# ViT block on one core: output weights taken out of the values, softmax on half the heads of two tiles, and p times v on four 64x64 quarters

## The chip, the cores and the metric

The kernel runs on one core of one Trainium2 chip. The metric is the device time of one execution in microseconds (us), the median of several. TensorE (PE, with its weight loads as PEld), VectorE (DVE), ScalarE (ACT), GpSimd (POOL) and SyncE (SP, which issues nearly all DMAs) each run their own instructions in the order in which they are written, and meet at semaphores.

## What is computed

The input is 64 images of 3x224x224. A patch embedding turns each into 196 places (14x14) of 128 features; an attention layer and a mixture-of-experts layer follow, each with a residual:

```python
h = einsum('bsk,ek->bse', patches(x), w) + b          # 64 x 196 x 128, k = 768
z = layernorm(h)
q, k, v = z @ Wq.T, z @ Wk.T, z @ Wv.T                 # 8 heads of 64
scores = einsum('qbhd,kbhd->qkbh', q, k) / 8; masked where key > query
h = h + (softmax(scores) @ v) @ Wo.T
h = h + experts(layernorm(h))                         # top 2 of 11 partitions, 6 experts, 341 hidden
```

The attention is called with the batch in the place of the sequence: for each of the 196 places, the 64 images attend to each other, causally. So one place has 64 queries, 64 keys and 8 heads, and 64x64 scores per head.

## The kernel before

The first stage makes everything up to the second layernorm; the expert stage, from about 752 us on, does the rest, and the change does not touch it. Places are taken in tiles of two (128 rows: place a = 0 or 1, times 64 images), and tiles in duos of two (e = 0 or 1): 49 duos. The stage is a software pipeline written out by hand. `step(n)` is called on every engine for n from -3 to 50 and holds, in an order written by hand, the scores and softmax of duo n, the embedding of duo n+2 (`emb`; patches are packed and turned one duo earlier), the queries and keys of duo n+1 (`key`), p times v of duo n-1 (`prev`), and the second layernorm's transposes of duo n-2 (`last`). Everything is unrolled.

TensorE in one step, in its order, with the lines of the profile: `scores` (L840: 32 float32 matmuls of 64x64 by 64, four quarters of the array in turn), `mix` (L863: 16 float32 matmuls of 128x64 weights by 128 columns), `values` (L827 to L829: 12 fp32r matmuls of 512 columns), `turn_z` (L789), `project` (L779: 6 float32 matmuls for each tile), `turn_x` (L766), `turn_z2` (L798), `turn_p` (L848), the other `project`, `keys` (L721 to L723: 24 fp32r matmuls of 256 columns), `turn_p`, `turn_x`. A float32 matmul shows as two records, a transpose or an fp32r matmul as one; each has a weight load of its own.

The values are not v but v times the output weights of a head pair (`vw`, from the fused weights `vo_hi`, `vo_lo` that `fuse_weights` makes at the start). They are four full banks per duo. `take_vw` on ScalarE copies six half banks (L572) and `move_vw` on VectorE the other two (L1093). `mix` then gives the attention output itself in `y_ps`.

VectorE in one step: `apply_mask` (L1080) twice, `maximum` (L1086) twice, `add_attention` (L1108) and its statistics (L1130), `finish_z2` (L1045), `sum_and_invert` (L1098, L1100), the low part of z (L1137), the second `sum_and_invert`, `move_vw`, `add_bias` and statistics (L1115, L1150), L1159, `pack` (L1057), and `finish_z` (L1034 to L1045). In duos 36 and later it also sums a row of places (`sum_row`, L1171). ScalarE makes the exponentials (L600), moves PSUM to SBUF (L563, L572, L582, L604), and makes the guess of 1/sqrt (`guess_rstd`, L556, L558). GpSimd subtracts the maximum (`shift`, L478) and multiplies by 1/sum (`divide`, L485). SyncE issues the image loads, half a strip of 14x2 places at a time.

At the start TensorE runs 18 dummy matmuls of 512 columns (L734) while the first images load.

Of the kernel before, what the change touches and what calls it, by code (L numbers as in the profile page):

```python
# [19 lines left out]
P = 128  # L20
# [11 lines left out]
D = 128  # L32
# [114 lines left out]
def build(nc, x, tok_w, tok_b, wq, wkv, wo, router_w, w1, b1, w2, b2, part_w, out):  # L147
    h1_dram = nc.dram_tensor("h1_dram", (IMAGES, PLACES, D), F32, kind="Internal").ap()
    ctx = ExitStack()
    with ctx:  # L150
# [35 lines left out]
        vw = sb("vw", [P, 2, 2, PAIRS, D], at=one)  # L186
# [5 lines left out]
        vo_hi = sb("vo_hi", [P, 2, PAIRS, D], F32R, at=one)  # L192
        vo_lo = sb("vo_lo", [P, 2, PAIRS, D], F32R, at=one)
# [4 lines left out]
        zT_hi = sb("zT_hi", [P, 2, P], F32R, at=one)  # L198
        zT_lo = sb("zT_lo", [P, 2, P], F32R, at=one)
        qk = sb("qk", [P, 2, PAIRS, 2, P], at=one)  # L200
# [46 lines left out]
        xT_ps = bank[0:2]  # L247
        kq_ps = bank[0:4]
        vw_ps = [bank[2:4], bank[0:2]]
        z_ps, z2_ps, t_ps = bank[4], bank[5], bank[6]  # L250
        y_ps, h_ps = bank[7][:, 0:2 * D], bank[7][:, 2 * D:4 * D]
# [17 lines left out]
        vw_ready, vw_done, vw_moved = sem("vw_ready"), sem("vw_done"), sem("vw_moved")  # L269
# [3 lines left out]
        pT_ready, pT_done, pv_ready, h1_done = sem("pT_ready"), sem("pT_done"), sem("pv_ready"), sem("h1_done")  # L273
# [257 lines left out]
        def _(act):  # L531
# [9 lines left out]
            def take_weights():  # L541

                for k, scale in enumerate((DH ** -0.5, 1.0)):
                    act.wait_ge(prep_pe, 4 + k)
                    act.activation(qk_hi[:, k, :, :], bank[5 + k][:, :].rearrange("p (t e) -> p t e", e=D),
                                   ACT.Copy, scale=scale).then_inc(prep_hi, 1)
                for q in range(2):
                    act.wait_ge(prep_pe, 6 + q)
                    act.activation(vo_hi[:, q, :, :], bank[3 - q][:, :].rearrange("p (t f) -> p t f", f=D),
                                   ACT.Copy).then_inc(prep_hi, 1)  # L550
# [9 lines left out]
            def take_x(m, e, h):  # L560
                act.wait_ge(xT_ready, m.count(4, 2 * e + h + 1))
                until(act, proj_ready, m.count(2, e - 1))
                act.activation(xT[:, e, 3 * h:3 * h + 3, :], xT_ps[h][:, 0:3 * P].rearrange("p (k t) -> p k t", t=P),  # L563
                               ACT.Copy).then_inc(xT_done, 1)

            def take_vw(n, e, q):

                act.wait_ge(vw_ready, n.count(4, (q + 3) if e == 0 else (q + 1)))
                if q == 0:
                    until(act, pv_ready, n.count(2, e - 1))  # L570
                for a in range(2 if e == 1 else 1):
                    act.activation(vw[q * IMAGES:(q + 1) * IMAGES, e, a, :, :],  # L572
                                   vw_ps[e][q][a * IMAGES:(a + 1) * IMAGES, :].rearrange("p (t f) -> p t f", f=D),
                                   ACT.Copy).then_inc(vw_done, 1)

            def take_kq(m, i):

                act.wait_ge(kq_ready, m.count(4, i + 1))
                if i == 0:
                    until(act, s_ready, m.count(1, 0))  # L580
                t = i // 2 * 2
                act.activation(qk[:, i % 2, t:t + 2, :, :],  # L582
                               kq_ps[i][:, :].rearrange("p (t e k) -> p t e k", e=2, k=P),
                               ACT.Copy).then_inc(kq_done, 1)

            def take_z(m):
                act.wait_ge(zT_ready, m.count(1, 1))
                act.activation(zT_hi[:, :, :], z_ps[:, 0:2 * P].rearrange("p (a t) -> p a t", t=P),
# [19 lines left out]
            def step(n):  # L608
                emb, key, prev, last = n.plus(2), n.plus(1), n.plus(-1), n.plus(-2)
                if emb.real():  # L610
                    take_x(emb, 0, 0)
                    take_x(emb, 0, 1)
                if n.real():
                    take_vw(n, 1, 0)
                    exponent(n, 0)
                    take_vw(n, 1, 1)
# [7 lines left out]
                if key.first():  # L624
                    take_z(key)
                    take_weights()
                if n.real():
                    take_vw(n, 0, 0)
                    take_vw(n, 0, 1)
# [4 lines left out]
                if key.real():  # L634
                    for i in range(PAIRS):
                        take_kq(key, i)
                if emb.real() or prev.real():
                    guess_rstd(n)
                if n.real():
# [79 lines left out]
        def _(pe):  # L719
# [13 lines left out]
            for i in range(18):  # L733
# [3 lines left out]
            def fuse_weights():  # L737

                pe.wait_ge(attn_w_in, 4 * 16)
                for t in range(PAIRS):  # L740
                    mm = pe.transpose(bank[2][:, t * P:(t + 1) * P], wo_raw[:, t * P:(t + 1) * P], ident[:, :])
                mm.then_inc(prep_pe, 1)
                for k, raw in enumerate((wq_raw, wk_raw)):
                    for t in range(PAIRS):
                        mm = pe.transpose(bank[5 + k][:, t * P:(t + 1) * P], raw[:, t, :], ident[:, :])
                    mm.then_inc(prep_pe, 1)
                pe.wait_ge(prep_lo, 1)
                for q in range(2):
                    for t in range(PAIRS):
                        r = slice(q * DH, (q + 1) * DH)  # L750
                        mm = pe.matmul(bank[3 - q][:, t * P:(t + 1) * P], wv_raw[r, t, :], woT[r, t, :],
                                       start=True, stop=True)
                    mm.then_inc(prep_pe, 1)
                pe.wait_ge(prep_lo, 3)

            def turn_x(m, e, h):

                pe.wait_ge(packed, m.count(4, 2 * e + h + 1))
                until(pe, xT_done, m.count(4, 2 * e + h - 1))
                if e == 0:  # L760
                    until(pe, kq_done, m.count(4, h - 7))
                elif m.plus(-2).real():
                    pe.wait_ge(vw_done, m.count(6, 2 * h - 10))
                for k in range(3):
                    row = (3 * h + k) * ROWS8
                    mm = pe.transpose(xT_ps[h][:, k * P:(k + 1) * P],  # L766
# [34 lines left out]
            def keys(m, i):  # L801
# [3 lines left out]
                if i == 2 and m.first():  # L805
                    pe.wait_ge(prep_lo, 5)
                if m.plus(-1).real():
                    if i < 2:
                        pe.wait_ge(vw_done, m.count(6, 2 * i - 4))
                    else:  # L810
                        pe.wait_ge(vw_done, m.count(6, i - 3))
                        pe.wait_ge(vw_moved, m.count(2, i - 3))
                for j in range(2):
                    t = i // 2 * 2 + j
                    mm = mm3(kq_ps[i][:, j * 2 * P:(j + 1) * 2 * P], qk_hi[:, i % 2, t, :], qk_lo[:, i % 2, t, :],
                             zT_hi[:, :, :].rearrange("p a t -> p (a t)"), zT_lo[:, :, :].rearrange("p a t -> p (a t)"),
# [3 lines left out]
            def values(n, e, q):  # L820

                if e == 0:
                    pe.wait_ge(kq_done, n.count(4, q + 3))
                elif n.plus(2).real():
                    pe.wait_ge(xT_done, n.count(4, q + 9))
                o, vo = vw_ps[e][q], (vo_hi[:, q, :, :], vo_lo[:, q, :, :])
                pe.matmul(o[:, :], zT_hi[:, e, :], vo[0], start=True, stop=False)  # L827
                pe.matmul(o[:, :], zT_hi[:, e, :], vo[1], start=False, stop=False)  # L828
                pe.matmul(o[:, :], zT_lo[:, e, :], vo[0], start=False, stop=True).then_inc(vw_ready, 1)  # L829

            def scores(n):
                pe.wait_ge(kq_done, n.count(4, 4))
                until(pe, z2T_done, n.count(2, -4))
                for e in range(2):
                    for t in range(PAIRS):
                        for r in range(2):
                            for a in range(2):
                                rows, s = slice(r * DH, (r + 1) * DH), slice(a * IMAGES, (a + 1) * IMAGES)
                                k = (e * PAIRS + t) * IMAGES
                                mm = pe.matmul(s_ps[s, r, k:k + IMAGES], qk[rows, 0, t, e, s], qk[rows, 1, t, e, s],  # L840
# [3 lines left out]
            def turn_p(m, e):  # L844
                pe.wait_ge(p_ready, m.count(2, e + 1))
                until(pe, pT_done, m.count(2, e))
                for t in range(PAIRS):
# [3 lines left out]
            def mix(m, e):  # L851

                pe.wait_ge(pT_done, m.count(2, e + 1))
                if e == 0:
                    pe.wait_ge(vw_done, m.count(6, 6))
                    pe.wait_ge(vw_moved, m.count(2, 2))
# [3 lines left out]
                for t in range(PAIRS):  # L860
                    for a in range(2):
                        s = slice(a * IMAGES, (a + 1) * IMAGES)
                        mm = pe.matmul(y_ps[s, e * D:(e + 1) * D], pT[:, e, t, s], vw[:, e, a, t, :],  # L863
                                       start=(t == 0), stop=(t == PAIRS - 1))
                mm.then_inc(pv_ready, 1)

            def step(n):
# [3 lines left out]
                if prev.real():  # L871
                    mix(prev, 0)
                    mix(prev, 1)
                if n.real():
                    for e in (1, 0):
                        for q in range(2):
                            values(n, e, q)
                if key.real() and not key.first():
                    turn_z(key)
                if emb.real():  # L880
                    project(emb, 0)
                    turn_x(emb, 1, 0)
                    turn_x(emb, 1, 1)
                if last.real():
                    turn_z2(last)
                if n.real():
                    turn_p(n, 0)
                if emb.real():
                    project(emb, 1)
                if key.first():  # L890
                    turn_z(key)
                    fuse_weights()
                if key.real():
                    for i in range(PAIRS):
                        keys(key, i)
                if n.real():
# [479 lines left out]
```

## Time and profile before

| | |
|---|---|
| median of 3 runs | 1060.48 us (1058.97 to 1061.4) |
| the profiled execution | 1060.21 us, of which the span of the trace is 1058.5 us |
| TensorE matmul, weight load | busy 97%, 89% of the span |
| VectorE, ScalarE, GpSimd | busy 78%, 73%, 22% |
| first stage, routing, expert stage | to about 724, to 752, to 1058.5 us |

Busy time is time in which an engine has an instruction under way. Matmul records overlap, so the cost of a matmul is read from the distance between starts, which the chain of work shows as the length of its pieces.

### The profile page before, as it was taken

What the parts mean: (1) busy time and instruction counts of PE and PEld (TensorE: products, weight loads), DVE (VectorE), ACT (ScalarE), POOL (GpSimd) and SP (SyncE); (2) the same over time, 40 slices, a digit from 0 to 9 for tenths busy, and PEclk for the clock granted to TensorE, in tenths of its full rate; (3) what the DMA queues carried; (4) which work ended last, traced back from release to release, by engine and by line L of the source; (5) the groups of instructions that cost most, each with busy time, mean ns of one, the idle gap of its engine ahead of it and who ended that gap; (6) DMA issues with size and microseconds to landing.
All of it is one profiled execution on the core that took longest, in us unless ns stands there. A gap on an engine that the chain in (4) does not pass through costs nothing.

```text
span 1058.5 us, 29152 instructions
## 1 busy us (share of the span) xinstructions
PE 1026.3 (97%) x10511; PEld 941.5 (89%) x10511; DVE 823.6 (78%) x2325; ACT 778.0 (73%) x1624; POOL 229.3 (22%) x255
## 2 busy tenths in 40 slices
PE   8899999999999999999999999996699999999998
PEld 4799999999989999999999999985699999999997
DVE  0677877787777778877877888877588888888887
ACT  1577777777777787777777777776488888888885
POOL 2132222333222233332222333224000000000000
PEclk9999999999999999999999999999699999999999
DMA  9870725435260707070625340000011111111111
GB/s 185 162 116 21 106 43 82 67 62 86 42 107 16 116 12 116 12 116 21 105 42 82 59 68 12 12 6 17 16 35 43 47 46 46 46 41 37 43 46 48
DMA packets 114642, 63.09 MB, mean 60 GB/s; under 512 B 90939, under 2 KB 114264, under 8 KB 114520
## 3 DMA queue, kind: packets, MB, share of 16 engines
q1 hardware_dynamic: 114232, 60.98, 31.8%
q8 instruction: 79, 1.29, 0.5%
q10 hardware_dynamic: 288, 0.46, 0.2%
q14 instruction: 43, 0.35, 0.1%
HBM read 48.58 MB, written 12.85 MB: 58 GB/s over the span
## 4 chain that ended last, share of the span: by engine, by line
PE 92%; DVE 4%; ACT 1%; issue 1%; POOL 1%; DMA 0%; DVEq 0%; ACTq 0%
PE bank L779 12%; PE bank L721 10%; PE bank L723 10%; PE bank L722 10%; PE bank L863 8%; PE bank L766 5%; PE bank L827 5%; PE s_ps L840 5%; PE bank L848 4%; PE bank L968 4%; PE bank L828 4%; PE bank L829 4%; PE s_ps L723 2%; PE s_ps L721 2%; PE s_ps L722 2%; PE bank L734 2%
## 5 line engine op out<-in xcount | busy, mean ns | idle before, releaser
L572 ACT ACTIVATE vw<-bank 64x512 f32<-64x512 f32 x294 | 173.6, 591 | 135.3 <-PE bank L829 130.5
L672 ACT ACTIVATE g<-bank,b_col 128x392 f32<-128x392 f32 x256 | 150.8, 589 | 54.1 <-PE bank L723 45.0
L478 POOL TENSOR_TENSOR sm<-sm,smax 128x512 f32<-128x512 f32 x98 | 100.3, 1045 | 400.5 <-DVE smax L1086 400.5
L1273 DVE TENSOR_TENSOR g_lo<-g,g_hi 128x392 fp32r<-128x392 f32 x192 | 108.6, 565 | 54.8 <-ACT g_hi L680 52.2
L779 PE MATMUL bank<-twT,xT 128*128 128x128 f32 x1176 | 147.8, 275 | 1.2 <-ACT xT L563 1.2
L779 PEld LDWEIGHTS bank<-twT,xT 128*128 128x128 f32 x1176 | 138.9, 192 | 2.2 <-ACT xT L563 1.5
L582 ACT ACTIVATE qk<-bank 128x512 f32<-128x512 f32 x196 | 117.2, 598 | 26.5 <-PE bank L723 4.7
L485 POOL TENSOR_TENSOR pe_<-pe_,sinv 128x512 f32<-128x512 f32 x98 | 102.3, 1044 | 119.6 <-DVE sinv L1100 119.6
L721 PE MATMUL bank<-zT_hi,qk_hi 128*128 128x256 f32 x392 | 114.8, 293 | 0.0
L723 PE MATMUL bank<-zT_lo,qk_hi 128*128 128x256 f32 x392 | 110.7, 282 | 0.0
L722 PE MATMUL bank<-zT_hi,qk_lo 128*128 128x256 f32 x392 | 110.6, 282 | 0.0
L721 PE MATMUL bank<-zp_hi,w_hi 128*128 128x392 f32 x256 | 109.4, 427 | 0.0
L563 ACT ACTIVATE xT<-bank 128x384 f32<-128x384 f32 x196 | 85.1, 488 | 24.3 <-PE bank L766 21.7
L863 PE MATMUL bank<-vw,pT 128*64 128x128 f32 x1568 | 97.8, 278 | 0.0
L863 PEld LDWEIGHTS bank<-vw,pT 128*64 128x64 f32 x1568 | 85.8, 138 | 3.4 <-issue 0.2
L723 PE MATMUL bank<-zp_lo,w_hi 128*128 128x392 f32 x256 | 88.5, 346 | 0.0
L722 PE MATMUL bank<-zp_hi,w_lo 128*128 128x392 f32 x256 | 87.8, 343 | 0.0
L1045 DVE TENSOR_SCALAR z<-h,moments,rstd 128x128 f32<-128x128 f32 x196 | 85.6, 477 | 2.0 <-DVE rstd L1040 0.3
L827 PE MATMUL bank<-vo_hi,zT_hi 128*128 128x512 f32 x196 | 82.6, 422 | 0.0
L766 PE MATMUL bank<-ident,patch 128*128 128x128 f32 x588 | 80.4, 273 | 2.0 <-DVE patch L1057 1.5
L828 PE MATMUL bank<-vo_lo,zT_hi 128*128 128x512 f32 x196 | 77.7, 396 | 0.7 <-issue 0.7
L1098 DVE TENSOR_REDUCE ssum<-pe_ 128x8 f32<-128x512 f32 x98 | 67.1, 685 | 14.3 <-ACT pe_ L600 9.7
(152 smaller groups left out, 2311.3 us busy)
## 6 DMA issues: line engine op xcount, KB each, us to landing
xbuf<-in_x SPq DMA_DIRECT2D x84, 448.0 KB, 10.2
h_dram<-h SPq DMA_DIRECT2D x98, 64.0 KB, 2.1
h_in<-h_dram SPq DMA_DIRECT2D x64, 98.0 KB
out<-o_sb SPq DMA_DIRECT2D x64, 98.0 KB
w_raw<-in_L_ffn_W SPq DMA_DIRECT2D x2, 511.5 KB
w_raw<-in_L_ffn_W SPq DMA_DIRECT2D x2, 448.0 KB
tw_raw<-in_L_tok_w ACTq DMA_DIRECT2D x1, 384.0 KB, 3.4
wq_raw<-in_L_attn_Wq SPq DMA_DIRECT2D x1, 256.0 KB, 8.9
```

Source lines behind the costliest of these rows:

```text
L572: act.activation(vw[q * IMAGES:(q + 1) * IMAGES, e, a, :, :], vw_ps[e][q][a * IMAGES:(a + 1) * IMAGES, :].rearrange("p (t f) -> p t f", f= ...
L582: act.activation(qk[:, i % 2, t:t + 2, :, :], kq_ps[i][:, :].rearrange("p (t e k) -> p t e k", e=2, k=P), ACT.Copy).then_inc(kq_done, 1)
L672: act.activation(g[:, ring(j, s, halves, 4), :], bank[ring(j, s, halves, 3)][:, 0:PT], ACT.Gelu, bias=b1_col[:, t:t + 1]).then_inc(gelu_do ...
L721: pe.matmul(o, a_hi, b_hi, start=start, stop=False)
L722: pe.matmul(o, a_lo, b_hi, start=False, stop=False)
L723: return pe.matmul(o, a_hi, b_lo, start=False, stop=stop)
L766: mm = pe.transpose(xT_ps[h][:, k * P:(k + 1) * P], patch[:, e, row:row + ROWS8, :].rearrange("p r c -> p (r c)"), ident[:, :])
L779: mm = pe.matmul(h_ps[:, e * D:(e + 1) * D], xT[:, e, k, :], twT[:, k, :], start=(k == 0), stop=(k == KT - 1))
L827: pe.matmul(o[:, :], zT_hi[:, e, :], vo[0], start=True, stop=False)
L828: pe.matmul(o[:, :], zT_hi[:, e, :], vo[1], start=False, stop=False)
L863: mm = pe.matmul(y_ps[s, e * D:(e + 1) * D], pT[:, e, t, s], vw[:, e, a, t, :], start=(t == 0), stop=(t == PAIRS - 1))
L1273: dve.tensor_tensor(g_lo[:, b, :], g[:, b, :], g_hi[:, b, :].bitcast(F32), ALU.subtract).then_inc(g_ready, 1)
```

## The change

The fused weights go. `values` now makes plain v: one bank for each place a, with the two tiles e on the partitions, so 6 matmuls of 512 columns for a duo in place of 12. The layouts of `zT`, `qk` and the scores change so that a softmax half is four heads of both tiles rather than eight heads of one, and a transposed p has (tile, key) on its partitions. `mix` becomes 32 float32 matmuls of 64x64 by 64 columns that go round the four quarters of the array, right behind `scores`. Its result, o transposed, is copied by ScalarE (`take_o`), and a new `attend` multiplies it by the output weights, 8 float32 matmuls of 128x128 by 128 columns. `add_attention` on VectorE now waits for `attend`. `finish_z2` moves from the early part of the next step to the end of this one, `guess_rstd` goes between the second and third `take_kq`, `turn_x` of the second tile goes ahead of both `project`, and the transposes of the weights, of which there are now no products, go ahead of the second duo's `project`. The dummy matmuls are 16.

```diff
-        xT_ps = bank[0:2]
+        xT_ps = [bank[0:2], bank[2:4]]
-        vw_ps = [bank[2:4], bank[0:2]]
+        v_ps, o_ps = bank[0:2], bank[2:4]
...
-            def take_vw(n, e, q):
-                act.wait_ge(vw_ready, n.count(4, (q + 3) if e == 0 else (q + 1)))
...
+            def take_v(n, a):
+                act.wait_ge(v_ready, n.count(2, a + 1))
+                if a == 0:
+                    until(act, pv_ready, n.count(1, 0))
+                act.activation(v[:, a, :, :], v_ps[a][:, :].rearrange("p (h f) -> p h f", f=DH),
+                               ACT.Copy).then_inc(v_done, 1)
+            def take_o(m, e):
+                act.wait_ge(pv_ready, m.count(1, 1))
+                until(act, att_ready, m.count(2, e - 1))
+                act.activation(oT[:, e, :, :], o_ps[e][:, :].rearrange("p (t q) -> p t q", q=P),
+                               ACT.Copy).then_inc(oT_done, 1)
...
+                if prev.real():
+                    take_o(prev, 0)
+                    take_o(prev, 1)
                 if n.real():
-                    take_vw(n, 1, 0)
+                    take_v(n, 0)
+                    take_v(n, 1)
                     exponent(n, 0)
-                    take_vw(n, 1, 1)
...
-            for i in range(18):
+            for i in range(16):
...
+            def values(n, a):
...
+                pe.matmul(o, hi, w_hi, start=True, stop=False)
+                pe.matmul(o, hi, w_lo, start=False, stop=False)
+                pe.matmul(o, lo, w_hi, start=False, stop=True).then_inc(v_ready, 1)
...
+            def mix(m):
+                pe.wait_ge(pT_done, m.count(2, 2))
+                pe.wait_ge(v_done, m.count(2, 2))
+                until(pe, oT_done, m.count(2, 0))
+                for t in range(PAIRS):
+                    for a in range(2):
+                        for e in range(2):
+                            for r in range(2):
...
+                                mm = pe.matmul(o_ps[e][r * DH:(r + 1) * DH, t * P + a * IMAGES:t * P + (a + 1) * IMAGES],
+                                               v[keys, a, 2 * t + r, :], pT[keys, t // 2, t % 2 * 2 + r, s],
+                                               start=True, stop=True)
+                mm.then_inc(pv_ready, 1)
+            def attend(m, e):
+                pe.wait_ge(oT_done, m.count(2, e + 1))
...
                 for t in range(PAIRS):
+                    mm = pe.matmul(y_ps[:, e * D:(e + 1) * D], oT[:, e, t, :], woT[:, t, :],
+                                   start=(t == 0), stop=(t == PAIRS - 1))
+                mm.then_inc(att_ready, 1)
...
                 if prev.real():
-                    mix(prev, 0)
-                    mix(prev, 1)
+                    mix(prev)
                 if n.real():
-                    for e in (1, 0):
-                        for q in range(2):
-                            values(n, e, q)
+                    values(n, 0)
+                    values(n, 1)
                 if key.real() and not key.first():
                     turn_z(key)
+                if prev.real():
+                    attend(prev, 0)
+                    attend(prev, 1)
+                if emb.real():
+                    turn_x(emb, 1, 0)
+                    turn_x(emb, 1, 1)
+                if key.first():
+                    turn_weights()
+                if last.real():
+                    turn_z2(last)
                 if emb.real():
                     project(emb, 0)
-                    turn_x(emb, 1, 0)
-                    turn_x(emb, 1, 1)
-                if last.real():
-                    turn_z2(last)
+                    project(emb, 1)
                 if n.real():
                     turn_p(n, 0)
-                if emb.real():
-                    project(emb, 1)
...
             def add_attention(m, e):
+                dve.wait_ge(att_ready, m.count(2, 2))
                 if e == 0:
-                    dve.wait_ge(pv_ready, m.count(2, 2))
```

VectorE's order in a step is now: both `apply_mask`, both `maximum`, both `add_attention`, both `sum_and_invert`, the low part of z, the statistics, `add_bias` and statistics, L1159's work, `pack`, `finish_z`, `finish_z2`. For the first duo `pack` goes ahead of `add_bias`, and `take_wo` (the copy of the turned output weights) comes before the second duo's `pack`. `move_vw` is gone.

## Rows read from the trace of the kernel before

**Rows 1.** The page: the span, and each engine's busy time, share and instructions.
```profile
span 1058.5 us, 29152 instructions
PE 1026.3 (97%) x10511; PEld 941.5 (89%) x10511; DVE 823.6 (78%) x2325; ACT 778.0 (73%) x1624; POOL 229.3 (22%) x255
```
**Rows 2.** The chain that ended last, whole span, at `scores`: start us, length us, what.
```profile
55.70 1.09 PE s_ps L840 x64
...
325.19 1.09 PE s_ps L840 x64
...
579.82 1.09 PE s_ps L840 x64
...
695.12 1.09 PE s_ps L840 x64
...
722.20 1.16 PE s_ps L840 x64
```
**Rows 3.** The same chain in the duo that starts at 325.19.
```profile
326.28 1.90 PE bank L863 x32
328.18 0.43 PE bank L827
...
330.94 0.23 PE bank L829
...
331.39 1.34 PE bank L779 x12
...
335.38 0.12 PE bank L721
...
338.24 0.44 PE bank L848 x4
```
**Rows 4.** Timeline of that duo, other engines: start us, us from first to last.
```profile
326.02 0.60 DVE L1045 TENSOR_SCALAR z<-h,moments,rstd 128x128 f32<-128x128 f32 x2 [0.27 <-DVE rstd L1040]
326.53 1.28 DVE L1080 TENSOR_TENSOR sm<-s_ps,mask 128x512 f32<-128x512 f32 x2
...
328.49 2.05 POOL L478 TENSOR_TENSOR sm<-sm,smax 128x512 f32<-128x512 f32 x2 [8.23 <-DVE smax L1086]
...
329.71 1.17 DVE L1045 TENSOR_SCALAR z<-h,moments,rstd 128x128 f32<-128x128 f32 x2
...
330.88 1.21 ACT L572 ACTIVATE vw<-bank 64x512 f32<-64x512 f32 x2
...
336.13 2.75 ACT L582 ACTIVATE qk<-bank 128x512 f32<-128x512 f32 x4
```
**Rows 5.** Stretches: length; busy (records) of each engine; clock; DMA share; GB/s.
```profile
56.00:70.00 14.00, 14.00 (x191) 12.95 (x186) 10.21 (x33) 10.33 (x22) 4.14 (x4) 1.00 1.20 184
70.00:325.00 255.00, 254.31 (x3232) 236.32 (x3224) 203.32 (x611) 192.00 (x414) 74.44 (x72) 1.00 0.41 66
325.00:339.00 14.00, 14.00 (x181) 13.05 (x180) 11.26 (x34) 10.58 (x23) 4.14 (x4) 1.00 0.05 12
```
**Rows 6.** Timeline of TensorE near 315.7 us; the brackets hold the idle time before.
```profile
315.72 0.39 PE L828 MATMUL bank<-vo_lo,zT_hi 128*128 128x512 f32 x1 [0.69 <-issue]
```
**Rows 7.** DMA queue of instructions: whole span, then 312 to 314 us.
```profile
q8 instruction: 79, 1.29, 0.5%
q8 instruction: 1, 0.02, 4.5%
```
**Rows 8.** Timeline of the start: `pack`, the first `turn_x`, the first `scores`.
```profile
21.08 1.17 DVE L1057 COPY patch<-xbuf 128x384 f32<-128x384 f32 x4 [21.08 <-DMA xbuf<-in_x]
...
23.02 0.82 PE L766 MATMUL bank<-ident,patch 128*128 128x128 f32 x6
...
42.38 1.16 PE L840 MATMUL s_ps<-qk 64*64 64x64 f32 x64
```
**Rows 9.** Timeline of VectorE: a row sum, and one instruction in the drain.
```profile
595.34 1.08 DVE L1171 TENSOR_REDUCE zpart<-z2T 128x64 f32<-128x896 f32 x1
...
734.30 2.27 DVE L1037 SCALAR_TENSOR_TENSOR newt<-newt,guess 128x2 f32<-128x2 f32 x1
```

More of the change, by code:

```diff
@@ L634, in step @@
                 if key.real():
-                    for i in range(PAIRS):
-                        take_kq(key, i)
+                    take_kq(key, 0)
+                    take_kq(key, 1)
                 if emb.real() or prev.real():
                     guess_rstd(n)
+                if key.real():
+                    take_kq(key, 2)
+                    take_kq(key, 3)
                 if n.real():
@@ L740, in fuse_weights, with turn_wo @@
+            def turn_wo():
                 for t in range(PAIRS):
-                    mm = pe.transpose(bank[2][:, t * P:(t + 1) * P], wo_raw[:, t * P:(t + 1) * P], ident[:, :])
+                    mm = pe.transpose(t_ps[:, t * P:(t + 1) * P], wo_raw[:, t * P:(t + 1) * P], ident[:, :])
                 mm.then_inc(prep_pe, 1)
[L743 to L746, printed above, removed]
@@ L804, in keys @@
                     pe.wait_ge(zT_lo_done, m.count(1, 1))
[L805 to L812, printed above, removed]
+                if i == 0 and m.first():
+                    pe.wait_ge(prep_lo, 2)
+                if i < 2 and m.plus(-1).real():
+                    pe.wait_ge(v_done, m.count(2, i - 1))
                 for j in range(2):
@@ L815, in keys @@
                     mm = mm3(kq_ps[i][:, j * 2 * P:(j + 1) * 2 * P], qk_hi[:, i % 2, t, :], qk_lo[:, i % 2, t, :],
-                             zT_hi[:, :, :].rearrange("p a t -> p (a t)"), zT_lo[:, :, :].rearrange("p a t -> p (a t)"),
+                             zT_hi[:, :, :, :].rearrange("p a e k -> p (a e k)"),
+                             zT_lo[:, :, :, :].rearrange("p a e k -> p (a e k)"),
                              True, True)
                 mm.then_inc(kq_ready, 1)
[L820 to L829, printed above, removed]
+            def values(n, a):
+                if n.plus(2).real():
+                    pe.wait_ge(xT_done, n.count(4, a + 9))
+                if n.first():
+                    pe.wait_ge(prep_lo, 3)
+                o = v_ps[a][:, :]
+                hi, lo = (zT[:, a, :, :].rearrange("p e k -> p (e k)") for zT in (zT_hi, zT_lo))
+                w_hi, w_lo = (w[:, :, :].rearrange("p t f -> p (t f)") for w in (wv_hi, wv_lo))
+                pe.matmul(o, hi, w_hi, start=True, stop=False)
+                pe.matmul(o, hi, w_lo, start=False, stop=False)
+                pe.matmul(o, lo, w_hi, start=False, stop=True).then_inc(v_ready, 1)
             def scores(n):
@@ L895, in step @@
                         keys(key, i)
+                if key.first():
+                    turn_wo()
                 if n.real():
@@ L1130, in step @@
                         dve.bn_stats(stats[:, 1, e, :], h1[:, prev.k % 2, e, :]).then_inc(stats_done[1], 1)
-                if n.plus(-2).real():
-                    finish_z2(n.plus(-2))
-                if n.real():
-                    sum_and_invert(n, 0)
-                if key.real():
-                    dve.wait_ge(zT_done, key.count(1, 1))
-                    dve.tensor_tensor(zT_lo[:, :, :], z_ps[:, 0:2 * P].rearrange("p (a t) -> p a t", t=P),
-                                      zT_hi[:, :, :].bitcast(F32), ALU.subtract).then_inc(zT_lo_done, 1)
-                if key.first():
-                    split_weights()
-                if n.real():
-                    sum_and_invert(n, 1)
-                    move_vw(n, 0)
-                    move_vw(n, 1)
+                if emb.first():
+                    for e in range(2):
+                        for h in range(HALVES):
+                            pack(n.plus(3), e, h)
                 if emb.real():
@@ L1150, in step @@
                         dve.bn_stats(stats[:, 0, e, :], h0[:, emb.tile(e) % HALF_W, :]).then_inc(stats_done[0], 1)
+                if key.first():
+                    take_wo()
                 if emb.real():
@@ L1161, in step @@
                     mom.then_inc(moments_done, 1)
-                if n.plus(3).real():
+                if n.plus(3).real() and not emb.first():
                     for e in range(2):
@@ L1166, in step @@
                 finish_z(n.plus(1))
+                if prev.real():
+                    finish_z2(prev)
             def sum_row(c):
```

135 lines of the change are left out of this document (58 added, 77 removed).

## The prediction

> **What bounds the kernel now.** The first page lines show TensorE busy for 97% of the span and no other engine above 78% [rows 1]; the chain says more. In it the duos of the first stage follow each other at equal distance: from 55.70 to 579.82 us are 37 duos, 14.17 us each, or 14.14 without one pause of 0.69 us [rows 2, 6]; the next 8 take 14.41 (579.82 to 695.12), the last two 27.1 together. Inside a duo the chain runs through TensorE's own instructions end to end [rows 3], at full clock [rows 5]. So a duo costs what TensorE's pieces add up to. The other engines have room, VectorE least: 11.26 us busy of 14.00 [rows 5]. I read the page, the chain, the chain and timeline of one duo, the waits, and then the places where the distance differs: the start, the one pause, the row sums and the drain.
>
> **TensorE's sum for a duo.** `values`: 12 matmuls are one start of 0.43 and 11 of 0.23, 2.99 us in all (328.18 to 331.17); six are 0.43 + 5 x 0.23 = 1.59. Saved: 1.40. `mix`: 1.90 [rows 3]. The new one has 32 float32 matmuls, 64 records, on 64x64 quarters with 64 columns, as `scores` has, in the same round of quarters: 1.09 [rows 2]. Saved: 0.81. Below it can't be expected to fall, and above I bound it by the old 1.90. `attend`: the nearest row is `project`, the same shape, 6 matmuls in 1.34 [rows 3], so 8 take 1.79. Net: -1.40 - 0.81 + 1.79 = -0.42; a duo of 13.73. In the row of `scores` 64 records start in 1.09 us, 17 ns apart.
> The Trainium skill (TensorE: Matmul & The Clock Gate, Part 1, "Wait — 56ns, not 53.3ns?") says that starts never come closer than about 25 ns however few the columns. By that `mix` would take 64 x 25 ns = 1.60 and the duo 14.24, no gain; the trace has 17 ns and does not agree, so I don't take it for the sum.
>
> **Are the new waits covered?** I walk the duo from the start of `scores` = 0. `mix` ends at 2.18, `values` at 3.77, `turn_z` at 3.99, `attend` at 5.78, `turn_x` and `turn_z2` at 6.66, both `project` at 9.34, `turn_p` at 9.78, `keys` at 12.64, `turn_p` at 13.08, `turn_x` at 13.73. A result of TensorE is seen by others some 0.2 later.
> ScalarE: `take_o` can run at 2.38, two of 0.60 each (half of the pair of L572, which has the same 512 columns [rows 4]), done at 3.58; `attend` asks at 3.99 and 4.88. `values` between `mix` and `attend` is the work that hides the copies; without it the wait would be 0.8. ScalarE's busy time falls from 10.58 [rows 5] by six half-bank copies and gains four full ones of the same length, 9.4. The tight spot is the end: keys' third bank is ready at 12.1, its fourth at 12.84; with the guess between the second and third copy they run at 12.34 and 12.94 and end at 13.54, where `scores` asks at 13.73 (the four copies took 2.75 [rows 4]). 0.2 to spare.
> VectorE: mask and maximum from 1.23 to 3.7 [rows 4], then idle until `attend` is seen at 5.95, 2.25 us of new waiting; queued behind it are both sums, so `divide`, so `turn_p`. By the same row durations sum and 1/sum end at 7.3, the first `divide` at 8.4 (a half of L478's kind of 1.04), and `turn_p` asks at 9.34: covered by 0.9. Busy: 11.26 - 1.42 (the gone `move_vw`) - 0.57 = 9.27; the 0.57 is `finish_z2`, which takes 1.17 under GpSimd's `shift` where the same instructions in `finish_z` take 0.60 [rows 4], and moves to where GpSimd is idle. 9.27 + 2.25 = 11.5 of 13.73. Its order ends at 14.3, and the next mask asks at 14.97: 0.7 to spare. So TensorE stays the bound: 37 duos x 0.42 = 15.5 us.
>
> **The row sums.** Eight duos have 14.41 since L1171's 1.08 [rows 9] delays the mask, and with it `turn_p`. In the new order the mask is late by 0.4, but VectorE then waits for `attend` anyway, and the delay is gone. Saved: 8 x (0.27 + 0.42) = 5.5. The duos at 695.12 and after are shorter of TensorE work and wait on others; I give them 0.9 together.
>
> **Start.** Patches are packed from 21.08, but `turn_x` comes at 23.02 [rows 8], when the dummies end. Two of these fewer (0.86 each) start it at 21.5. Packing the second duo ahead of `add_bias` and turning the weights early shorten the next steps; against that stands `take_wo` ahead of `pack` and of the statistics: it is done at about 37.7, so moments, guess and the third and fourth copy of the keys come after it, and the first `scores` at about 39.7 instead of 42.38 [rows 8]. Saved: 2.7. The first duo has no `mix` and no `attend`, so it loses 14.14 - 1.90 before and 13.73 - 2.88 after; with its softmax chain (turned p not before 7.1) it takes 11.45 instead of 13.3: 1.8.
> **Drain.** `attend` and two copies come behind the last `mix`, about 1.5 us more; but VectorE is held there while GpSimd splits weights (an instruction on 128x2 elements takes 2.27 [rows 9]), which hides them, and `finish_z2` comes earlier: 0.8 saved.
>
> **Sum of the work.** 15.5 + 5.5 + 0.9 + 2.7 + 1.8 + 0.8 = 27.2 us.
>
> **The supply of instructions.** The pause of 0.69 before a `values` matmul [rows 6] has no releaser: TensorE waited for nothing. The instruction queue brought one packet just before, which took 4.5% x 16 x 2 us = 1.44 us, while image loads filled the DMA engines [rows 7] (a share above 1, as in the loaded stretch from 56 to 70 us [rows 5]). 79 packets for 21,022 records of TensorE [rows 1, 7] are one for about 266 records, and 1.29 MB / 79 is 16 KB each. I read the pause as such a packet that came after the records in hand were used up. Before, the densest 256 are the 192 of `scores` and `mix` in 2.99 plus 64 in about 3.3 around them: 6.3 us. After, `scores` and `mix` are 128 + 128 records in 2.18 us. A duo has 361 + 84 = 445 records in 13.73: 256 take 7.9 on the mean instead of 10.0. Loads are under way in 0.41 / 1.20 = a third of the time [rows 5], 16 duos of 48. Bounds: nothing (no further pause), and 2.1 us in each of the 16, 34 us, if the packets had as little to spare as the one that paused. If spare times were spread evenly over 6 us, windows 2.1 us shorter make a packet late by 2.1^2 / 12 = 0.37 on the mean, 1.74 packets a duo, 0.64 x 16 = 10 us. I take 10.
> The Trainium skill (Runtime: NRT & Kernel Launch, Instruction fetch mechanics) says that instructions come in blocks of 16 KiB, 256 of them, the next fetched while the current one runs, and calls that mostly hidden. The packet size in the trace agrees; by "hidden" the term would be 0 and the time 1033.
>
> **Forecast.** 1060.2 - 27.2 + 10 = 1043 us, against the profiled execution's own 1060.21, which is the median of the runs within 0.3.
>
> **Rivals.**
> *Supply hidden.* Only the work counts: 1060.2 - 27.2 = 1033. For it: one pause in 48 duos before. Against: that pause, and twice the density. 0.28.
> *Forecast*, with 3 to 16 us of pauses: 1036 to 1049. 0.42.
> *Supply starves the bursts.* Each duo under a load pauses for its packet at the burst. From 27.2 / 16 = 1.7 us per such duo it is no gain, beyond that slower; at the bound of 2.1 us it is 1067. 0.16, of which 0.05 slower: this is the case of the other sign.
> *Quarters of p times v don't stream as the scores do.* Their operands lie otherwise; at the old 1.90 they cost 0.81 x 48 = 39 more: 1072 without pauses. From 1.46 us for `mix` the forecast is no gain. Against: `scores`, same tile, same order. 0.05. By the 25 ns of the Trainium skill (TensorE: Matmul & The Clock Gate, same section) it would be this rival, with 1.60 in the place of 1.46.
> *Another engine becomes the bound.* If moments come later than 11.9, or the copies of keys take 0.3 more, ScalarE delays `scores`: 0.5 per duo is 24 us, 1057 without pauses beside it, 1067 with. For it: 0.2 to spare; against: the walk. 0.09.
>
> **Numbers.** A difference under 0.2% can't be told from none. Faster: 0.28 + 0.42 + 0.09 + 0.02 + 0.05 = 0.86; same 0.03; slower 0.05 + 0.03 + 0.03 = 0.11. The range from 1031 (the hidden case and 2 us of errors in start and drain) to 1058 (25 us of pauses, or half of another engine's delay) leaves out about 0.08 + 0.03 + 0.03 above and 0.04 below.
>
> **What the profile after would show.** `scores` and `mix` of 64 records each in 1.09; `values` 1.59; 16 records of `attend` in 1.79; distances between `scores` of 13.73 in duos without image loads, and up to some us more, with idle time of TensorE put down to issue, during them. No duo longer for the row sums. First `scores` near 39.7. VectorE waiting 2 us for TensorE ahead of `add_attention`. I am wrong if the idle time of TensorE names ScalarE's L582 or GpSimd's `divide`, if quiet duos differ from 13.73 by more than 0.2, or if pauses come without loads.

## The result, and where the time went

| | median us | runs | ratio to before, 95% interval |
|---|---|---|---|
| before | 1061.48 (1058.97 to 1062.23) | 10 | |
| changed | 1056.79 (1050.39 to 1059.56) | 10 | 0.9947 [0.9932, 0.9962] |

The change makes the kernel faster by 0.5%, not by the 1.6% forecast. 1056.79 lies inside the stated range, but the gain of about 5 us is less than a third of the forecast 17. The runs also spread over 9 us, where those of before spread over 3. The profiled execution took 1058.13 us, 1056.3 of it the span; its differences are taken from the span of before, 1058.5.

The page of the changed kernel, to set beside [rows 1]:
```profile
span 1056.3 us, 32848 instructions
PE 1003.6 (95%) x12553; PEld 942.1 (89%) x12553; DVE 717.6 (68%) x2226; ACT 708.1 (67%) x1525; POOL 227.2 (22%) x255
```
All busy times have fallen, VectorE's by 106 us, and TensorE is busy for 23 us less in a span only 2 us shorter: it now waits. The chain at `scores` (start, length), to set beside [rows 2], shows where:
```profile
51.32 1.09 PE s_ps L840 x64
...
181.67 1.09 PE s_ps L840 x64
195.24 1.09 PE s_ps L840 x64
...
403.66 1.09 PE s_ps L840 x64
423.07 1.09 PE s_ps L840 x64
...
691.70 1.09 PE s_ps L840 x64
...
718.78 1.16 PE s_ps L840 x64
```
A quiet duo takes 13.57 us (181.67 to 195.24), but the one at 403.66 takes 19.41. The 45 duos from 51.32 to 691.70 took 640.38, where 45 x 13.57 is 610.65. So 29.7 us went into single long duos. The same 45 took 639.42 before (55.70 to 695.12 [rows 2]).

The chain inside the quiet duo, to set beside [rows 3]:
```profile
182.76 0.93 PE bank L863 x64
183.69 0.43 PE bank L827
...
185.05 0.23 PE bank L829
...
185.50 1.79 PE bank L876 x16
...
188.16 2.68 PE bank L780 x24
```
`mix` (L863), with twice the records, takes 0.93 instead of 1.90. `values` takes 1.59 (183.69 to 185.28), `attend` (L876) 1.79. Every piece adds up without a wait.

What TensorE waited for from 56 to 690 us (who, total, times, longest):
```profile
PE bank L863 <- issue: 10.2, 7, 4.0
PE s_ps L790 <- issue: 2.8, 1, 2.8
PE bank L876 <- issue: 2.8, 1, 2.8
PE bank L780 <- issue: 2.3, 2, 1.3
PE s_ps L799 <- issue: 2.0, 1, 2.0
PE bank L829 <- issue: 0.7, 1, 0.7
```
All of it, 20.8 us, is "issue": no engine and no image is named, and the waits stand at six different places. The longest one in the timeline of TensorE, then the instruction queue from 406 to 408 us, and the stretches around it (columns as in [rows 5]):
```profile
404.57 0.99 PE L863 MATMUL bank<-pT,v 64*64 64x64 f32 x55
409.58 0.35 PE L863 MATMUL bank<-pT,v 64*64 64x64 f32 x9 [4.02 <-issue]
...
412.60 2.51 PE L876 MATMUL bank<-woT,oT 128*128 128x128 f32 x16
```
```profile
q8 instruction: 1, 0.02, 4.5%
```
```profile
398.00:404.00 6.00, 6.00 (x76) 5.83 (x77) 4.45 (x22) 3.99 (x10) 1.19 (x2) 1.00 1.01 169
404.00:412.00 8.00, 3.98 (x122) 3.34 (x115) 2.48 (x4) 2.14 (x5) 2.04 (x2) 0.90 1.20 178
```
TensorE stops after 55 of the 64 records of `mix`, in mid-burst, waits 4.02 us and goes on. Image loads fill the DMA engines (share 1.20), and one packet of instructions arrives during the wait. Number all of TensorE's records in the trace from 0 in order of their starts (matmuls, weight loads and its other instructions). Between 50 and 690 us eleven pauses have more than 1 us between two starts, and the last record ahead of each is number 960, 1216, 2752, 4032, 7616, 9152, 10432, 12224, 14016, 16832 and 18624. Each is 192 more than a multiple of 256, and so is the number at the one pause of before [rows 6], 7616. They lie on one grid of blocks of 256 instructions, whatever the instruction there does. The packets of the instruction queue fit this in time: the one in this wait ended at 407.76, 1.8 us before TensorE went on, and in each of the eleven pauses a packet had ended 1.2 to 1.8 us before TensorE went on (1.8 at [rows 6]).
The blocks on this grid also show how fast instructions are used up. The shortest between 50 and 690 us took 6.3 us before and takes 2.5 now. But a short block is not needed for a pause: the blocks that ended in one had taken 2.8 to 7.1 us, three of them about 7, as the block did that ended at the pause of before (7.2).
The Trainium skill (Runtime: NRT & Kernel Launch, Instruction fetch mechanics) has blocks of 256 instructions, the next fetched while one runs. The trace agrees with the 256; that the crossing is mostly hidden holds for the kernel before (one pause), and does not hold for the changed one under its image loads.

A pause can cost more than its idle time. `scores` at 403.66 to 423.07 is 5.84 over a quiet duo, with 4.02 of idle: the granted clock, 1.00 before, is 0.90 over the stretch to 412 us, and right behind the pause matmuls of 512 columns started 0.43 us apart instead of 0.23 (half speed, 1.2 GHz). This followed three of the eleven pauses, as these stretches show (columns as in [rows 5]; the clock comes behind the five engines):
```profile
116.00:121.00 5.00, 4.30 (x24) 4.21 (x24) 0.75 (x4) 0.45 (x2) 1.40 (x2) 0.66 0.84 129
410.00:414.00 4.00, 4.00 (x16) 3.37 (x17) 0.00 (x0) 3.26 (x7) 0.00 (x0) 0.57 1.19 173
557.00:561.00 4.00, 4.00 (x24) 4.00 (x22) 2.30 (x8) 1.12 (x4) 2.04 (x2) 0.57 1.20 176
```
The idle times ahead of the three were 2.0, 4.0 and 2.8 us; behind another of 2.8 (at 613 us) the clock stayed at 1.00. So of the 29.7 us, 20.8 are idle and at most 5.1 are the half clock (0.34 x 5 + 0.43 x 4 + 0.43 x 4). The other 4 were not taken apart: the duo of the pause of 0.97 at 67.6 us, for one, is 1.28 longer at full clock, and some duos without a listed wait are 0.2 to 0.5 longer.

### The profile page after: what moved, and what is told of

Read it like the earlier page. It is cut to its first block, busy times and chain, and to the rows that moved or that the text cites. A ratio compares the mean times of both kernels' runs of the same rounds, so it can differ in the third digit from the quotient of the medians.

```text
span 1056.3 us, 32848 instructions
## 1 busy us (share of the span) xinstructions
PE 1003.6 (95%) x12553; PEld 942.1 (89%) x12553; DVE 717.6 (68%) x2226; ACT 708.1 (67%) x1525; POOL 227.2 (22%) x255
## 4 chain that ended last, share of the span: by engine, by line
PE 92%; issue 2%; DVE 2%; DMA 1%; ACT 1%; SPq 1%; POOL 0%; DVEq 0%; ACTq 0%
PE bank L780 12%; PE bank L729 10%; PE bank L731 10%; PE bank L730 10%; PE bank L876 9%; PE bank L767 6%; PE s_ps L840 5%; PE bank L863 5%; PE bank L850 4%; PE bank L985 4%; PE bank L827 3%; PE s_ps L731 2%; PE s_ps L729 2%; PE s_ps L730 2%; PE bank L829 2%
## 5 line engine op out<-in xcount | busy, mean ns | idle before, releaser
L780 PE MATMUL bank<-twT,xT 128*128 128x128 f32 x1176 | 143.4, 279 | 3.6 <-issue 2.3
L609 ACT ACTIVATE pT<-bank 128x512 f32<-128x512 f32 x98 | 58.4, 596 | 126.6 <-PE bank L850 126.6
L587 ACT ACTIVATE qk<-bank 128x512 f32<-128x512 f32 x196 | 113.3, 594 | 14.4 <-PE bank L731 3.6
L1118 DVE TENSOR_TENSOR h<-bank,h 128x128 f32<-128x128 f32 x98 | 23.9, 287 | 119.6 <-PE bank L876 119.6
L578 ACT ACTIVATE oT<-bank 128x512 f32<-128x512 f32 x98 | 53.3, 595 | 75.4 <-PE bank L863 75.4
L876 PE MATMUL bank<-woT,oT 128*128 128x128 f32 x784 | 98.1, 279 | 3.5 <-issue 2.8
L876 PEld LDWEIGHTS bank<-woT,oT 128*128 128x128 f32 x784 | 93.8, 196 | 3.8 <-issue 2.9
L1097 DVE TENSOR_TENSOR sm<-s_ps,mask 128x512 f32<-128x512 f32 x98 | 63.0, 684 | 35.0 <-PE s_ps L840 35.0
L729 PEld LDWEIGHTS bank<-zT_hi,qk_hi 128*128 128x128 f32 x392 | 75.6, 193 | 1.6 <-DVE zT_lo L1145 1.2
```

The source lines that it names most:

```text
L587: act.activation(qk[:, i % 2, t:t + 2, :, :, :].rearrange("p t a e k -> p t (a e k)"), kq_ps[i][:, :].rearrange("p (t x) -> p t x", x=2 * ...
L729: pe.matmul(o, a_hi, b_hi, start=start, stop=False)
L780: mm = pe.matmul(h_ps[:, e * D:(e + 1) * D], xT[:, e, k, :], twT[:, k, :], start=(k == 0), stop=(k == KT - 1))
L876: mm = pe.matmul(y_ps[:, e * D:(e + 1) * D], oT[:, e, t, :], woT[:, t, :], start=(t == 0), stop=(t == PAIRS - 1))
```

## The experiments

Ratios are to the kernel before, timed beside each (1060.95 us for experiments 1 to 4, 1060.87 for 5 and 6, 1061.08 for 7 to 10).

**1. The changed kernel with small image loads.**
```diff
+                rows = PATCH if isinstance(r, int) and r == 0 else 1
                 for c in range(CHANNELS):
-                    eng.dma_start(xbuf[a * IMAGES:(a + 1) * IMAGES, half, c * PATCH:(c + 1) * PATCH, :],
-                                  src[:, c, :, :]).then_inc(x_in[half], 16)
+                    eng.dma_start(xbuf[a * IMAGES:(a + 1) * IMAGES, half, c * PATCH:c * PATCH + rows, :],
+                                  src[:, c, 0:rows, :]).then_inc(x_in[half], 16)
```
This leaves out 15 of 16 rows of each patch of strips 1 to 6, so those are computed from stale data.

> The changed kernel, but the image loads of strips 1 to 6 fetch 1 row of 16 (same number of DMAs and waits), so most patches are stale and the output is not the reference's. Theory 1 (TensorE pauses because blocks of instructions come late while image loads fill the DMA engines): TensorE's issue pauses of 1 to 4 us vanish, duos are 13.57 us throughout, time 1056.8 - 29 = about 1028 (1026 to 1032). Theory 2 (scores and mix take up instructions faster than the queue can bring them, loads or not): most pauses stay, time above 1045. Theory 3 (the pauses have another cause, a wait that the profile does not name): no change, 1050 to 1059.

1028.46 us (1027.89 to 1028.77), ratio 0.9692 [0.9677, 0.9707]. From 50 to 690 us TensorE waited 0.5 us for issue. Theory 1 holds; the other two are out. But for these 0.5 us the pauses need the image loads.

**2. The kernel before with small image loads** (the same edit).

> The kernel before with the same cut of the image loads of strips 1 to 6 to 1 row of 16; the output is not the reference's. Theory 1: it loses only its one pause of 0.7 us, time 1059 to 1061. If image loads slowed the matmuls or copies themselves (rival), it would gain several us: below 1056.

1058.66 us, ratio 0.9976 [0.9967, 0.9986], 2.3 us below its reference and 0.3 under the lower end of what was expected. The loads cost the old kernel little, and don't slow matmuls as such. So of the 28 us between 1056.79 and 1028.46 at most some 2 belong to the loads in any other way.

**3. The changed kernel with the loads spread out.** Nothing is left out.
```diff
-                if a.k % HALF_W == HALF_W // 2 and more(a):
-                    sp.wait_ge(packed, a.count(4, 2))
-                    load_x(sp, next_strip(a), 0)
...
+                w, r = n.k % HALF_W, n.k // HALF_W + 1
+                pieces = n.k >= 0 and r < GRID // 2 and w != 3
+                half, at = (0, w) if w < 3 else (1, w - 4)
...
+                if pieces:
...
+                    sp.wait_ge(s_ready, n.count(1, 1))
+                    load_piece(sp, r, half, 2 * at)
                 if n.plus(-1).real():
                     save_h1(n.plus(-1))
+                if pieces:
+                    load_piece(sp, r, half, 2 * at + 1)
```


> The changed kernel with all its image loads, but each half strip's six DMAs go out two per duo over three duos, one behind the scores and one behind the save of h1, instead of six in a row. Nothing is left out. Theory 1: a block of instructions finds at most one or two DMAs ahead of it, so most of the 29 us of pauses go: 1030 to 1038. Theory 2: pauses stay, above 1045. A rival cost: SyncE now waits for the scores ahead of each load, which could delay the saves of h1; then VectorE waits at add_attention and duos exceed 13.6.

1029.70 us (1029.02 to 1031.33), ratio 0.9711 [0.9697, 0.9725]: within 1.2 us of the time without the loads, and just under what was expected. TensorE's waits from 50 to 690 us:
```profile
PE bank L860 <- POOL pe_ L498: 2.3, 1, 2.3
PE bank L873 <- issue: 1.9, 3, 1.3
PE s_ps L850 <- ACT qk L597: 0.2, 1, 0.2
```
The same bytes, 1.9 us of issue waits instead of 20.8 (the first row belongs to a duo of the drain). The rival cost of the later saves of h1 did not appear: quiet duos have 13.57. So what hurts is not the sum of the loads but how they are issued, six in a row. The edit also ties each load to a point of the duo (one goes out right behind the scores), and no run tells the smaller number from the new place.

**4. The changed kernel with `mix` apart from `scores`.**
```diff
-                if prev.real():
-                    mix(prev)
                 if n.real():
                     values(n, 0)
+                if prev.real():
+                    mix(prev)
+                if n.real():
                     values(n, 1)
...
+                if last.real():
+                    turn_z2(last)
                 if prev.real():
                     attend(prev, 0)
```


> The changed kernel with one of the two values products between scores and mix (order: scores, values 0, mix, values 1, turn_z, turn_z2, attend). Same instructions, loads as they are. The densest 256 instructions take 3.0 us instead of 2.0. If the density of that burst sets the pauses, they fall from 29 to some 15 to 20 us and quiet duos stay near 13.6 to 13.75: 1043 to 1052. If only the number of blocks asked for during loads counts, the pauses stay near 29 and the time at 1055 to 1062.

1069.52 us, ratio 1.0073 [1.0055, 1.0091]: slower than the changed kernel by 13. Its chain in a quiet duo:
```profile
184.65 1.09 PE bank L863 x64
185.74 0.43 PE bank L827
...
189.52 2.89 PE bank L780 x24
```
A quiet duo is 14.15 (182.66 to 196.81), 0.58 more: `mix` 0.16, a second first start of `values` 0.20, and 0.21 within `project`. That is 28 us in 48 duos. The issue waits from 50 to 690 us came to 10.6 us instead of 20.8, so in the one profile of each kernel the thinner burst comes with half the waits, but this was bought with 28 us of work. Its pauses are on the same grid. The expectation missed the price of the order: its quiet duo was 13.6 to 13.75, its time 1043 to 1052. Why `project` takes 0.21 more was not found.
The Trainium skill (TensorEngine Tiling (Array Packing), Key Properties) says that a change of the tiling mode drains the array. The trace fits it: `mix` takes 0.93 right behind `scores`, on the same 64x64 quarters, and 1.09 behind `values`, 0.16 more.

**5 and 6. The kernel before with the scores computed twice, with and without image loads.**
```diff
-                for e in range(2):
+                for e in (0, 1, 0, 1):
```


> The kernel before, with each duo's scores computed twice into the same place: 64 more records of matmul and 64 of weight load right behind the scores, nothing of the change. The work costs 49 x 0.93 = 46 us. If dense blocks of instructions under image loads are what pauses TensorE, this kernel, whose mix is the old one, now pauses too, by some 15 to 30 us beyond that: 1120 to 1137. If the pauses belong to something else in the change (take_o, attend, the new orders), it pauses no more than before: 1105 to 1109.

> The same with the image loads of strips 1 to 6 cut to 1 row of 16, so the output is not the reference's. Both theories: no pauses, 1058.7 + 46 = 1104 to 1106. The difference to the run before this one is the cost of the pauses.

1150.68 us (1144.26 to 1153.0), ratio 1.0821 [1.0783, 1.0859], and 1109.38 us (1109.01 to 1113.22), ratio 1.0462 [1.0437, 1.0488]. Experiment 6 leaves out rows of the images as experiment 1 does. Nothing of the change is in the two, and the loads cost the old kernel with a dense burst 41 us, more than the expected 15 to 30, where without the burst they cost 2.3. TensorE's waits from 56 to 740 us in the first:
```profile
PE bank L863 <- issue: 16.0, 8, 5.0
PE s_ps L840 <- issue: 12.4, 8, 3.9
PE bank L828 <- issue: 2.3, 1, 2.3
PE bank L779 <- issue: 1.4, 1, 1.4
```
In the second, 2.0 us in all. The second is also 3 us above its expected 1104 to 1106: ordinary duos have 15.08, the 0.93 more that was reckoned, but some fourteen are 0.1 to 0.9 longer, so a dense burst is not quite free of delays without the loads either. The pauses of the first stand on the same grid (1472, 3008, 5056, 6592 and so on, all 192 above a multiple of 256). So neither `attend` nor the new orders are needed for pauses; more instructions in a burst and image loads together are enough.

**7. One move undone: the guess last** (on top of the spread loads).
```diff
                 if key.real():
                     take_kq(key, 0)
                     take_kq(key, 1)
-                if emb.real() or prev.real():
-                    guess_rstd(n)
-                if key.real():
                     take_kq(key, 2)
                     take_kq(key, 3)
+                if emb.real() or prev.real():
+                    guess_rstd(n)
```


> The changed kernel with spread loads and one of its moves undone: guess_rstd behind all four copies of the keys, as before the change. By the walk of a duo the mask comes 0.9 late, which VectorE's wait for attend takes up: no change, 1029 to 1031. If that wait is not slack (rival: another engine is close to bound), each duo is 0.5 to 0.9 longer: 1050 or more.

1036.62 us, ratio 0.9763 [0.9742, 0.9785]: 7 us slower than experiment 3, between the two expectations. Ordinary duos keep 13.57. The eight with a row sum have 14.13, and the last full one is 2.4 longer. TensorE's wait that is new:
```profile
PE s_ps L799 <- DVE sm L1106: 3.8, 10, 0.7
```
The late mask is not only awaited by the softmax: `turn_z` writes its bank and waits for it. I had left that reader out. So the move of the guess is what frees the row sums.

**8. Another move undone: `finish_z2` early** (on top of the spread loads).
```diff
+                if n.plus(-2).real():
+                    finish_z2(n.plus(-2))
                 if n.real():
                     sum_and_invert(n, 0)
...
-                if prev.real():
-                    finish_z2(prev)
```


> The changed kernel with spread loads and another move undone: finish_z2 of duo n-2 ahead of the sums, as before the change, instead of at the end of the step. It is then done at about 7.0 of a duo, where TensorE's turn_z2 asks at 6.4: each duo 0.5 to 0.7 longer, 1052 to 1064. If the wait were covered, 1029 to 1031.

1064.93 us, ratio 1.0035 [1.0024, 1.0046]: 0.9 above what was expected; an ordinary duo takes 14.29, 0.72 more, and the wait is the one that was named (here `turn_z2` is L809, in the trace from 50 to 690 us):
```profile
PE s_ps L809 <- DVE z L1072: 23.3, 44, 0.5
```
With `finish_z2` where it was, the change would be slower than the kernel before even with the loads spread out.

**9 and 10. Keeping the clock up in the drain and in the routing** (on top of the spread loads; in both, at the start, the third duo is packed and moments made ahead of `take_wo`; the last added line of the diff is in experiment 10 alone).
```diff
+            def keep_busy(b, times):
+                for i in range(times):
+                    pe.matmul(b[:, :], ident[:, :], mask[:, :, :].rearrange("p h k -> p (h k)"), start=True, stop=True)
...
             def turn_p(m, e):
-                pe.wait_ge(p_ready, m.count(2, e + 1))
                 until(pe, pT_done, m.count(2, e))
+                keep_busy(t_ps, {(DUOS - 2, 0): 2, (DUOS - 1, 0): 2, (DUOS - 1, 1): 1}.get((m.k, e), 0))
+                pe.wait_ge(p_ready, m.count(2, e + 1))
...
+                if prev.real() and prev.k == DUOS - 1:
+                    keep_busy(bank[0], 1)
                 if prev.real():
                     attend(prev, 0)
...
+            keep_busy(bank[5], 3)
             pe.wait_ge(route_vec, 13)
```


> The changed kernel with spread image loads, two more edits, nothing left out. In the last two duos and ahead of the last attend TensorE fills its waits with 6 dummy matmuls of 512 columns, so that its clock is not halved in the drain; at the start the third duo is packed, and moments are made, ahead of take_wo. If the drain lost its time to the halved clock (keys 0.21 apart instead of 0.12, attend 3.79 us instead of 1.79), it gains 3 to 5 us, and the start 1: 1024 to 1027. If the drain is bound by the softmax chain and by VectorE held up by GpSimd, only the start counts: 1028 to 1029.5; dummies too long for their waits would cost up to 2.

> The same with 3 more dummy matmuls while TensorE waits for the routing, ahead of the expert stage. If the half clock at the start of the expert stage (matmuls 0.32 apart until about 758 us) costs what it shows, it gains 2 to 3 us on the one before. If three are too few to lift the clock, or the routing chain is held up by them, 0 or a loss of 1.

1025.67 us (1022.23 to 1026.66), ratio 0.9659 [0.9638, 0.9679], and 1025.15 us (1022.71 to 1029.01), ratio 0.9669 [0.9647, 0.9692]. These are the two fastest versions, and their intervals overlap. In the profile of experiment 9 the first `scores` starts at 36.74 instead of 38.61 in experiment 3, and from the last `scores` to the expert stage it takes 28.5 us (686.06 to 714.57) instead of 30.7 (690.51 to 721.18). The third set of dummies, in experiment 10, did nothing measurable. In the profile they took 5.16 us at the half clock, longer than the wait they were to fill; the matmuls after them ran faster, and the two profiled spans are equal (1020.9). It stays open whether fewer would help.

## Why the prediction was right and wrong, point by point

Differences of the two profiled spans, in us saved:

| step of the prediction | forecast | measured |
|---|---|---|
| work of the 45 duos from the second on, row sums included | 21.0 | 28.8 |
| supply of instructions | -10 | -29.7 |
| start and first duo | 2.7 + 1.8 | 4.4 (55.70 to 51.32) |
| the two last full duos | 0.9 | 0.0 |
| drain and routing | 0.8 | -1.3 (29.63 to 30.94) |
| sum | 17.2 | 2.2 |

The 28.8 holds the one pause of before; without it the work saved is 28.1, and the supply cost 29.0 more than before.

**The step that failed is the supply of instructions.** The mechanism was the forecast's, read from one pause of 0.69 us, and experiments 1, 3, 5 and 6 show it: blocks of 256 instructions come late when image loads stand in front of them, and the change uses blocks up faster, with 256 instructions in the 2.0 us of `scores` and `mix`. The term was mis-sized, 10 instead of 29.7, near its bound of 34. The number of late packets came out about right: 2.1 / 6 = 0.35 of 28 packets (1.74 in each of 16 duos) are 10, and eleven pauses were over 1 us. What each one costs did not: 2.7 us (29.7 / 11) instead of 1.05 (half of 2.1). The prediction shortened every window by 2.1 us, the change of the mean of a duo, although its own lines have the densest 256 go from 6.3 to 2.18; in the trace the shortest block went from 6.3 to 2.5, and waits reached 4.0, above the 2.1 that was called the bound. And a pause was priced at its idle time, where half clock and other delays added 9 to the 20.8.
The 29.7 us are more than the 27.2 at which the rival in which the supply starves the bursts (0.16) has no gain. That 1056.79 is still a gain, and inside the range, is luck: the work came out 7 us better than forecast, an error of the other sign, and without it the time would be near 1064. That the runs spread over 9 us fits the pauses, and without loads (experiment 1) they spread over 1 us, with the loads spread out over 2.

**The work came out better.** `values` (1.59) and `attend` (1.79) were exact. `mix` was put at the 1.09 of `scores` and took 0.93, since it follows a piece of the same tiling and `scores` carries the 0.16 of the change; experiment 4 has the 1.09 back when `values` stands between. 45 x 0.16 = 7.2 us is the surplus over the forecast 21.0. The 25 ns between starts of the Trainium skill (TensorE: Matmul & The Clock Gate, Part 1), which would have had 1.60, are off further: 64 records in 0.93 us are 15 ns apart. The rival of slow quarters is out.

**The new waits were covered as walked.** VectorE waits for `attend`, 115.5 us in all; between 56 and 720 us:
```profile
DVE h L1118 <- PE bank L876: 115.5, 47, 7.8
```
That is 2.46 a duo, 2.25 forecast; pauses of TensorE are in it (the longest wait is 7.8), and in experiment 3 it is 97.6 us, 2.08 a duo. No quiet duo is longer for it, and the row sums are free, as forecast. Experiments 7 and 8 show how near this is: undoing the one move costs 7 us, the other 35.

**The start was right** to 0.1 in its sum, by luck: the first `scores` came at 38.98 (39.7 forecast), 0.7 better, and the first duo saved 1.0 instead of 1.8. Experiment 9, with packing and moments ahead of `take_wo`, gains 1.9 us there, so these did wait for `take_wo`.

**The drain was wrong.** The longer tail was to hide behind VectorE, held up by GpSimd. But the last `mix` and `attend` ran at the half clock, and the hold-up is gone: L1037, with its 2.27 us [rows 9], takes 0.17 in the new chain (there L1054). The chain after:
```profile
729.98 2.03 PE bank L863 x64
...
732.68 3.79 PE bank L876 x16
```
2.03 for `mix` instead of 0.93, and 3.79 for `attend` instead of 1.79, 3.1 us in all. With dummies ahead of them (experiment 9):
```profile
697.65 1.16 PE bank L878 x64
...
699.87 1.80 PE bank L891 x16
```
I took the durations of a full-clock stretch into one where TensorE had just been idle for 2.3 us at a time (at 713 and at 727 us), then 0.8 and 0.7.

## What to carry to other kernels

When a change makes matmuls smaller and more, count the instructions as well as the columns: here more than half a duo's worth of TensorE instructions now runs in 2 us, and 27 of the 31 us that the change can give were lost until the image loads were spread. Spreading six back-to-back DMAs over three rounds gave them back, at no cost that shows in a quiet duo. One short idle time on the busiest engine that names no releaser, beside a full DMA queue, is worth an experiment before the change is judged; taking the loads away is the cheap one.

## What the runs showed of the hardware that was not expected

- TensorE waited for its own instructions at block starts that lie 256 records apart, 11 times by over 1 us among the 80 block starts from 50 to 690 us, idle for up to 4.0 us in the changed kernel and up to 5.0 in experiment 5. In every such pause a packet of instructions had ended 1.2 to 1.8 us before TensorE went on. This was with image loads of 448 KB issued six in a row (DMA share 1.20 around the longest pause); with two in each of three duos the waits are 1.9 us in the whole stage.
- Idle times of 2.0, 4.0 and 2.8 us in the first stage were followed by matmuls at 1.2 GHz, with 0.43 us instead of 0.23 between starts of 512 columns behind the second; another of 2.8 us was not. In the drain idle times of 2.3 us were.
- Float32 matmuls of 64x64 by 64 columns on four quarters start 15 ns apart for each record (64 in 0.93 us), 17 ns (64 in 1.09 us) behind a piece of another tiling.
